# Second score group moved behind the first transposes, and VectorE's first turned copy between the two maxima

## The chip, the cores and the metric

The kernel runs on 1 core of one Trainium2 chip. The metric is the device time of one execution in microseconds (us); a median of several executions stands for a kernel, and one execution of it was recorded by the hardware profiler. The engines are TensorE (PE in the rows; its weight loads are PEld), VectorE (DVE), ScalarE (ACT), GpSimd (POOL) and SyncE (SP).

## The reference, cut to what matters

One decoder layer on x of 2 x 256 x 256 (batch, tokens, width): self-attention, cross attention to a context of 2 x 512 x 64, and a mixture of experts with a shared expert, each followed by a residual sum and a layer norm. The change lies in the cross attention:

```python
kv_rope = kv_c * cos[None] + _rotate_half(kv_c) * sin[None]
q_r = jnp.einsum('bshq,hqr->bhsr', q_big, W_qr)
k_r = jnp.einsum('bld,hdr->bhlr', kv_rope, W_kr)
scores = jnp.einsum('bhsr,bhlr->bhsl', q_r, k_r)
attn = jax.nn.softmax(scores, axis=-1)
ctx_c = jnp.einsum('bhsl,bld->bhsd', attn, kv_rope)
```

There are 16 heads, 256 query tokens and 512 context rows in each of the 2 batches. The kernel folds the weights of a head into one matrix M before the queries and one matrix U behind the context product.

## The kernel before, in words

The program is written engine by engine: each engine has its own list of instructions, in the order of the Python loops, and semaphores tie the lists together. Nothing reorders them, so an instruction that waits holds all that stands behind it on its engine.

The cross attention goes through 16 units (`NUNIT`), one for each batch and pair of heads: unit n has batch n // 8 and pair n % 8. The work of a unit is spread over three turns of the loop over n. For unit n the steps are:

- `query(n)` (TensorE) makes the queries of both heads from M; ScalarE (`query_out`) and VectorE (`query_lo`) split them in a high and a low part.
- `xscores(n, qt)` (TensorE), for the query tiles qt = 0 and 1 of 128 rows each: six matmuls, three terms of the split by two heads, into PSUM banks 2 qt and 2 qt + 1. The two heads lie on the two halves of the partitions and use tiles of 64 rows.
- `xmax(n, qt)` (VectorE) takes the negated row maxima of both heads at once; `xexp(n, qt)` (ScalarE) makes the exponentials and their sums; `xrecip(n, qt)` (VectorE) the reciprocals of the sums; `normalised(n, qt)` (GpSimd) the products.
- `probs_T(n, qt, hh)` (TensorE) turns the probabilities of head hh with four transposes, into bank 4 for head 0 and bank 5 for head 1. `turned(n, qt)` copies bank 4 on ScalarE and bank 5 on VectorE; there is one such buffer for each head, so the next transposes wait for both copies.
- `xpv(n)` (TensorE) multiplies with the context, 16 matmuls on tiles of 64 columns; `context_out(n)` copies the result.

In turn n TensorE works on the scores of unit n, the transposes of unit n - 1, the product of unit n - 2 and the query of unit n + 2. Turn 0 also holds the self-attention's last product, sum (`attn_sum`) and the last M (`last_M`); turns 2 and 3 the self-attention's projections (`attn_proj`), turns 10 and 11 output projections of batch 0 (`out_proj`). On VectorE turn 0 has the self-attention's last reciprocal behind the maxima, turn 14 begins with the routing of batch 0's tokens (`routing(0)`) and ends with two scaled inputs of experts (`scaled`).

The second maximum's results are used by `xexp(n, 1)`; on ScalarE `turned(n - 1, 1)` stands behind that.

Of the kernel before, what the change touches and what calls it, by code (L numbers as in the profile page):

```python
# [47 lines left out]
def decoder_layer(nc, f1, f1b, f2, f3, x_rows, wo_pad, wa, wb, wm, wu, kvb, w13, w2, shw, out):  # L48
    stack = ExitStack()
    with stack:  # L50
# [359 lines left out]
        def _(pe):  # L410
            def bank(k):
                return ps[:, k, :]
# [98 lines left out]
            def attn_pv(i):  # L511
                b, gg = i // NG, i % NG
                pe.wait_ge(exp_sb, 2 * i + 2)
                if i == 0:
                    pe.wait_ge(v_sb, 2)
                    pe.wait_ge(k_sb, 4)
                else:
                    pe.wait_ge(rcp_sb, i)
                for kc in range(2):
                    for hh in range(4):  # L520
                        mm = pe.matmul(ps[32 * hh:32 * hh + 32, 4, 0:SEQ], V1[:, 2 * b + kc, 4 * gg + hh, :],  # L521
                                       probs[:, i % 2, hh, kc * SEQ:(kc + 1) * SEQ], start=(kc == 0), stop=(kc == 1),
                                       tile_position=(0, 32 * hh))
                mm.then_inc(pv_done, 1)

            def attn_sum(i):
                b, gg = i // NG, i % NG
                pe.wait_ge(ct_sb, i + 1)
                pe.matmul(ps[:, 4, SEQ:2 * SEQ], sel, CT[:, gg, b * SEQ:(b + 1) * SEQ], start=True, stop=True).then_inc(sum_ps, 1)  # L529
# [16 lines left out]
            def normed_T(k, src, t, bank_no):  # L546

                pe.wait_ge(norm_sb[k], t + 1)
                for c in range(2):
                    mm = pe.transpose(ps[:, bank_no, c * P:(c + 1) * P], src[:, t, c * P:(c + 1) * P], ident)  # L550
                mm.then_inc(nT_ps[k], 1)
# [74 lines left out]
            def last_M():  # L626
                pe.wait_ge(MT_out, NPAIR)
                pe.wait_ge(nT_sb[0], 2)
                for cc in range(2):
                    mm = pe.transpose(ps[:, 7, cc * P:(cc + 1) * P], MT_sb[:, cc * P:(cc + 1) * P], ident)  # L630
                mm.then_inc(bu_ps, 1)
# [48 lines left out]
            def xscores(n, qt):  # L680

                b, s = n // NPAIR, n % NQ
                if qt == 0:
                    pe.wait_ge(xq_sb, n + 1)
                    pe.wait_ge(xqlo_sb, n + 1)
                if n == 0 and qt == 0:
                    pe.wait_ge(max_sb, 2 * NGRP)
                    pe.wait_ge(kvT_sb, 2)
                    pe.wait_ge(kvlo_sb, 2)
                if n == 0 and qt == 1:  # L690
                    pe.wait_ge(exp_sb, 2 * NGRP)
                if n >= 1:
                    pe.wait_ge(xexp_sb, 4 * (n - 1) + 2 * qt + 2)
                terms = ((Qhi, kvT_hi), (Qhi, kvT_lo), (Qlo, kvT_hi))
                for i, (q, k) in enumerate(terms):
                    for hh in range(2):
                        rows = slice(DC * hh, DC * hh + DC)
                        mm = pe.matmul(bank(2 * qt + hh), q[rows, s, qt * P:(qt + 1) * P], k[rows, b * LK:(b + 1) * LK],  # L698
                                       start=(i == 0), stop=(i == 2), tile_position=(DC * hh, 0))
                mm.then_inc(xs_ps, 1)  # L700

            def probs_T(n, qt, hh):

                if n == 0 and qt == 0:
                    if hh == 0:
                        pe.wait_ge(rcp_sb, NGRP)
                    else:
                        pe.wait_ge(U_out, NPAIR)
                else:
                    pe.wait_ge((xT_act, xT_dve)[hh], 2 * n + qt)  # L710
                if n == NUNIT - 1 and qt == 1:
                    pe.wait_ge(xlast_sb, hh + 1)
                else:
                    pe.wait_ge(xnorm_sb, 4 * n + 2 * qt + hh + 1)
                for kc in range(NKC):
                    mm = pe.transpose(ps[:, 4 + hh, kc * P:(kc + 1) * P], Pq[:, n % 2, qt, hh, kc * P:(kc + 1) * P], ident)  # L716
                mm.then_inc(xT_ps, 1)
# [103 lines left out]
            for n in range(NUNIT):  # L821
                for r in range(4):
                    if n == 0 and r == 0:
                        attn_pv(NGRP - 1)
                    if n == 0 and r == 1:
                        attn_sum(NGRP - 1)
                        last_M()
                    if r == 0:
                        xscores(n, 0)
                        xscores(n, 1)  # L830
                    if n >= 1 and r in (1, 3):
                        for hh in range(2):
                            probs_T(n - 1, r // 2, hh)
                    if n >= 2 and r == 2:
                        xpv(n - 2)
                    if r == 3 and n + 2 < NUNIT:
                        query(n + 2)

                    if n in (2, 3) and r == 0:
                        attn_proj(n)  # L840
                    if n == 5 and r in (1, 3):
                        if r == 1:
                            pe.wait_ge(r_sb[0], NT)
                        else:
                            pe.wait_ge(nT_sb[0], 3)
                        normed_T(0, x1, 2 + r // 2, 7)
                    if n == NE + 2:
                        out_proj(0, 2 * r)
                        out_proj(0, 2 * r + 1)
                    if n == NE + 3 and r >= 1:  # L850
                        for p in range(3 * (r - 1), min(3 * r, NPAIR)):
                            out_proj(1, p)
                    if n == NE + 4 and r == 3:
                        pe.wait_ge(r_sb[1], 2)
                        normed_T(1, x2, 0, 7)
                    if n == NE + 5 and r == 1:
                        pe.wait_ge(nT_sb[1], 1)
                        normed_T(1, x2, 1, 7)
                    if n == NE + 5 and r == 3:
                        gate_scores(0, ps[:, 7, 0:SEQ])  # L860
# [229 lines left out]
        def _(dve):  # L1090
# [119 lines left out]
            def xmax(n, qt):  # L1210
                dve.wait_ge(xs_ps, 2 * n + qt + 1)
                v.tensor_reduce(xmneg[:, n % 2, qt, :], ps[:, 2 * qt:2 * qt + 2, :], AX.X, ALU.max,  # L1212
                                negate=True).then_inc(xmax_sb, 1)

            def turned(n, qt):
                dve.wait_ge(xT_ps, 4 * n + 2 * qt + 2)
                if n == 0:
                    dve.wait_ge(pv_done, NGRP)
                if n >= 2:
                    dve.wait_ge(xpv_done, n - 1)  # L1220
                v.tensor_copy(probs[:, n % 2, :, SEQ + qt * P:SEQ + (qt + 1) * P],  # L1221
                              ps[:, 5, :].rearrange("p (k q) -> p k q", k=NKC)).then_inc(xT_dve, 1)
# [45 lines left out]
            for n in range(NUNIT):  # L1268
                if n == NPAIR + 3:
                    norm_stats(1, 0, ps[:, 7, 0:SEQ], x1)  # L1270
                if n == NPAIR + 6:
                    routing(0)
                xmax(n, 0)
                xmax(n, 1)
                if n == 0:
                    reciprocals(NGRP - 1)
                if n >= 1:
                    turned(n - 1, 0)
                xrecip(n, 0)
                if n >= 2:  # L1280
                    context_out(n - 2)
                if n == NPAIR + 4:
                    norm_apply(1, 0, x2)
                    norm_stats(1, 1, ps[:, 7, 0:SEQ], x1)
                if n in (4, 5):
                    norm_apply(0, n - 2, x1)
                if n >= 1:
                    turned(n - 1, 1)
                xrecip(n, 1)
                if n + 2 < NUNIT:  # L1290
                    query_lo(n + 2)
                if n == NPAIR + 6:
                    scaled(0, 0)
                    scaled(0, 1)
                if n == NPAIR + 4:
                    norm_apply(1, 1, x2)
                if n in (2, 3):
                    norm_stats(0, n, ps[:, 7, (n % 2) * D:(n % 2) * D + D], x_nat)
            n = NUNIT - 1
# [146 lines left out]
```

## Time and profile before

| what | value |
|---|---|
| median of 3 executions | 238.9 us (238.66 to 252.04) |
| profiled execution | 239.55 us, of which the span 237.8 us |
| TensorE busy | 219.3 us, 92% of the span |
| VectorE busy | 156.3 us, 66% |
| ScalarE busy | 122.5 us, 52% |
| GpSimd busy | 111.4 us, 47% |
| the chain of waits, by engine | TensorE 78%, VectorE 12%, ScalarE 3%, GpSimd 3% |

The span runs from the first to the last instruction that the profiler recorded; the time has 1.75 us more around it. Busy shares are means over the whole span. The chain of waits is followed back from the last instruction, at each step to what released it, or to the instruction before it on its engine. In the rows a line such as L698 is a line of the kernel, "x2" counts instructions, and a bracket at the end gives the idle time of the engine before the instruction and what ended it.

### The profile page before, as it was taken

How to read it: one execution, taken by the hardware profiler on the slowest of the kernel's cores; microseconds unless marked ns; L12 is line 12 of the kernel's file. 1: busy time of each engine (PE TensorE's matmuls, PEld its weight loads, DVE VectorE, ACT ScalarE, POOL GpSimd, SP SyncE). 2: the span in 40 equal slices, each digit the busy share in tenths (PEclk: the TensorE clock that was granted, in tenths of full speed). 3: DMA queues.
4: the chain of work that ended last, by engine and by line, in shares of the span. 5: the costliest groups of instructions: out<-in, count | busy, mean ns of one | idle time of the engine just before them, and what ended most of it. 6: DMA issues, size and time to landing. Idle time of an engine off the chain costs nothing.

```text
span 237.8 us, 4644 instructions
## 1 busy us (share of the span) xinstructions
PE 219.3 (92%) x1728; PEld 150.6 (63%) x1730; DVE 156.3 (66%) x270; ACT 122.5 (52%) x298; POOL 111.4 (47%) x148
## 2 busy tenths in 40 slices
PE   7999999999899869999999999999999969967990
PEld 2755566556665547776776677767775647856770
DVE  2277476666753766659867777374989984458554
ACT  2514555665255563467666664651773462275580
POOL 4296950111220395746656666454563665216202
PEclk9999999999999999999999999999999999999998
DMA  6999700000002770000000000000000000000011
GB/s 228 420 403 407 310 3 0 3 1 3 1 3 68 124 145 0 3 0 0 0 4 0 3 0 3 1 0 3 0 0 0 4 0 3 0 0 0 3 45 44
DMA packets 4341, 13.28 MB, mean 56 GB/s; under 512 B 480, under 2 KB 992, under 8 KB 4192
## 3 DMA queue, kind: packets, MB, share of 16 engines
q1 hardware_dynamic: 3888, 10.90, 12.0%
q0 software_dynamic: 288, 1.57, 3.6%
q10 hardware_dynamic: 144, 0.52, 0.6%
q8 instruction: 14, 0.23, 0.4%
q14 instruction: 7, 0.06, 0.1%
HBM read 14.04 MB, written 0.52 MB: 61 GB/s over the span
## 4 chain that ended last, share of the span: by engine, by line
PE 78%; DVE 12%; ACT 3%; POOL 3%; issue 3%; POOLq 0%; DVEq 0%
PE ps L716 11%; PE ps L729 11%; PE ps L698 8%; PE ps L473 6%; PE ps L677 6%; PE ps L743 5%; PE ps L542 3%; PE ps L521 3%; PE ps L800 3%; PE ps L433 2%; DVE xmneg L1212 2%; DVE xs L1263 2%; PE ps L488 2%; PE ps L623 2%; PE ps L529 2%
## 5 line engine op out<-in xcount | busy, mean ns | idle before, releaser
L368 POOL TENSOR_TENSOR Pq<-Pq,xrcp 128x512 f32<-128x512 f32 x62 | 63.1, 1046 | 44.0 <-DVE xrcp L1226 43.8
L1002 ACT ACTIVATE Pq<-ps,xmneg 128x512 f32<-128x512 f32 x64 | 43.1, 691 | 4.5 <-DVE xmneg L1212 4.5
L716 PE MATMUL ps<-f_sb,Pq 128*128 128x128 f32 x256 | 35.4, 279 | 4.4 <-DVE probs L1221 2.8
L1212 DVE TENSOR_REDUCE xmneg<-ps 128x2 f32<-128x1024 f32 x32 | 37.5, 1215 | 2.6 <-PE ps L698 2.3
L1011 ACT ACTIVATE probs<-ps 128x512 f32<-128x512 f32 x32 | 19.4, 605 | 37.9 <-PE ps L716 37.9
L716 PEld LDWEIGHTS ps<-f_sb,Pq 128*128 128x128 f32 x256 | 27.8, 141 | 15.6 <-issue 11.1
L729 PE MATMUL ps<-probs,kv_dup 128*64 128x256 f32 x256 | 31.2, 385 | 0.1
L1221 DVE COPY probs<-ps 128x512 f32<-128x512 f32 x32 | 22.0, 687 | 13.5 <-PE ps L716 13.5
L942 ACT ACTIVATE probs<-ps 128x1024 f32<-128x1024 f32 x16 | 16.4, 1024 | 21.0 <-PE ps L488 21.0
L337 POOL TENSOR_TENSOR CN<-CT,rcp 128x256 f32<-128x256 f32 x8 | 5.8, 728 | 39.6 <-DVE rcp L1140 32.9
L1109 DVE TENSOR_REDUCE mpad<-ps 128x4 f32<-128x1024 f32 x16 | 19.4, 1210 | 7.3 <-PE ps L473 7.1
L729 PEld LDWEIGHTS ps<-probs,kv_dup 128*64 128x64 f32 x256 | 17.1, 136 | 10.3 <-issue 3.0
L1140 DVE RECIPROCAL rcp<-ps 128x256 f32<-128x256 f32 x8 | 14.0, 1756 | 8.1 <-PE ps L529 8.1
L473 PE MATMUL ps<-QK 17*128 17x256 f32 x128 | 18.1, 400 | 0.4 <-DVE mpad L1109 0.2
L488 PE MATMUL ps<-QK 17*128 17x256 f32 x128 | 18.1, 400 | 0.0
L677 PE MATMUL ps<-x1T,M_sb 128*128 128x256 f32 x64 | 16.4, 381 | 0.2 <-issue 0.2
L743 PE MATMUL ps<-U_sb,ctxn 128*128 128x256 f32 x64 | 16.0, 386 | 0.0
L698 PE MATMUL ps<-kvT_hi,Qhi 64*128 64x512 f32 x64 | 14.4, 446 | 1.3 <-ACT Pq L1002 1.3
L473 PEld LDWEIGHTS ps<-QK 17*128 17x128 f32 x128 | 11.1, 184 | 4.6 <-issue 4.5
L1002 ACT ACTIVATION_READ_ACCUMULATOR Pq<-ps,xmneg 128x1 f32 x64 | 13.5, 211 | 0.0
L341 POOL TENSOR_TENSOR rstd<-mv,eps_col 128x1 f32<-128x1 f32 x12 | 2.4, 202 | 23.2 <-DVE mv L1153 23.2
L743 PEld LDWEIGHTS ps<-U_sb,ctxn 128*128 128x128 f32 x64 | 11.4, 190 | 2.7 <-issue 1.5
(133 smaller groups left out, 377.3 us busy)
## 6 DMA issues: line engine op xcount, KB each, us to landing
wu_sb<-in_wu SPq DMA_DIRECT2D x4, 640.0 KB, 11.4
wm_sb<-in_wm SPq DMA_DIRECT2D x4, 512.0 KB, 12.2
wb_sb<-in_wb SPq DMA_DIRECT2D x4, 384.0 KB, 10.3
wa_sb<-in_wa SPq DMA_DIRECT2D x4, 256.0 KB, 9.8
w13T<-in_w POOLq DMA_DIRECT2D x1, 1024.0 KB, 8.3
f_sb<-in_f ACTq DMA_DIRECT2D x1, 512.0 KB, 4.7
kvb_sb<-in_kvb SPq DMA_DIRECT2D x1, 512.0 KB, 7.7
x_nat<-in_x_rows SPq DMA_DIRECT2D x1, 512.0 KB, 15.6
```

What stands on the lines that cost most here:

```text
L368: g.tensor_tensor(Pq[:, n % 2, qt, hh, :], Pq[:, n % 2, qt, hh, :], xrcp[:, n % 2, qt, hh:hh + 1].broadcast_to([P, LK]), ALU.mult).then_in ...
L473: mx = pe.matmul(ps[:, k, s * SEQ:(s + 1) * SEQ], QK[rows, 1, gg, b * SEQ + s * P:b * SEQ + (s + 1) * P], QK[rows, 0, gg, b * SEQ:(b + 1) ...
L488: ex = pe.matmul(ps[:, 2 + k, s * SEQ:(s + 1) * SEQ], QK[rows, 0, g2, b2 * SEQ + s * P:b2 * SEQ + (s + 1) * P], QK[rows, 1, g2, b2 * SEQ:( ...
L677: mm = pe.matmul(ps[:, query_bank(n), 0:SEQ], M_sb[:, c, p, :], x1T[:, c, b * SEQ:(b + 1) * SEQ], start=(c == 0), stop=(c == 1))
L698: mm = pe.matmul(bank(2 * qt + hh), q[rows, s, qt * P:(qt + 1) * P], k[rows, b * LK:(b + 1) * LK], start=(i == 0), stop=(i == 2), tile_pos ...
L716: mm = pe.transpose(ps[:, 4 + hh, kc * P:(kc + 1) * P], Pq[:, n % 2, qt, hh, kc * P:(kc + 1) * P], ident)
L729: mm = pe.matmul(ps[DC * hh:DC * hh + DC, 6, 0:SEQ], kv_dup[:, NKC * b + kc, 0, :], probs[:, n % 2, kc, hh * SEQ:(hh + 1) * SEQ], start=(k ...
L743: mm = pe.matmul(o, ctxn[:, p, t * P:(t + 1) * P], U_sb[:, p, :], start=(p == 0), stop=(p == NPAIR - 1))
L1002: a.activation(Pq[:, n % 2, qt, hh, :], ps[:, 2 * qt + hh, :], ACT.Exp, bias=xmneg[:, n % 2, qt, hh:hh + 1], accum_out=xsums[:, n % 2, qt, ...
L1011: a.activation(probs[:, n % 2, :, qt * P:(qt + 1) * P], ps[:, 4, :].rearrange("p (k q) -> p k q", k=NKC), ACT.Copy).then_inc(xT_act, 1)
L1212: v.tensor_reduce(xmneg[:, n % 2, qt, :], ps[:, 2 * qt:2 * qt + 2, :], AX.X, ALU.max, negate=True).then_inc(xmax_sb, 1)
L1221: v.tensor_copy(probs[:, n % 2, :, SEQ + qt * P:SEQ + (qt + 1) * P], ps[:, 5, :].rearrange("p (k q) -> p k q", k=NKC)).then_inc(xT_dve, 1)
```

## The change

On TensorE `xscores(n, 1)` no longer follows `xscores(n, 0)` directly; it stands behind the two calls of `probs_T(n - 1, 0, hh)`. In turn 0, which has no such transposes, it comes behind `attn_sum` and `last_M`; in turns 2 and 3 behind `attn_proj` too, and in turn 10 behind the first two output projections. On VectorE `turned(n - 1, 0)` stands between `xmax(n, 0)` and `xmax(n, 1)`, no longer behind both. Instructions, sizes, buffers and semaphore counts stay as they are.

```diff
@@ tensor engine @@
                     if r == 0:
                         xscores(n, 0)
-                        xscores(n, 1)
                     if n >= 1 and r in (1, 3):
                         for hh in range(2):
                             probs_T(n - 1, r // 2, hh)
+                    if r == 1:
+                        xscores(n, 1)
                     if n >= 2 and r == 2:
                         xpv(n - 2)
@@ vector engine @@
                 xmax(n, 0)
+                if n >= 1:
+                    turned(n - 1, 0)
                 xmax(n, 1)
                 if n == 0:
                     reciprocals(NGRP - 1)
-                if n >= 1:
-                    turned(n - 1, 0)
                 xrecip(n, 0)
```

## Rows read from the trace of the kernel before

**Rows 1.** Stretches: from:to us, length, busy us (instructions) by engine, granted clock, DMA.
```profile
78.20:88.25 10.05, 7.12 (x48) 4.53 (x45) 7.75 (x10) 6.06 (x17) 6.01 (x10) 1.00 0.86 159
88.25:178.00 89.75, 89.75 (x644) 65.06 (x644) 63.67 (x114) 52.68 (x142) 53.21 (x58) 1.00 0.00 1
178.00:194.00 16.00, 13.12 (x100) 8.93 (x101) 14.61 (x28) 8.26 (x23) 8.14 (x9) 1.00 0.01 2
194.00:204.00 10.00, 10.00 (x69) 7.69 (x69) 4.14 (x9) 1.96 (x4) 5.36 (x9) 1.00 0.01 2
```
**Rows 2.** Chain of waits, units 0 and 1: start us, length us, engine, line.
```profile
80.30 1.22 DVE xmneg L1212
...
84.07 4.05 POOL Pq L368 x4
```
**Rows 3.** Chain of waits, units 14 and 15.
```profile
177.85 0.81 PE ps L754 x8
...
193.32 0.50 ACT probs L1011
...
193.86 1.95 PE ps L729 x16
```
**Rows 4.** TensorE in order of time, unit 9: start us, duration us, instruction.
```profile
138.37 0.50 PE L698 MATMUL ps<-kvT_hi,Qhi 64*128 64x512 f32 x2
...
139.64 0.40 PE L698 MATMUL ps<-kvT_hi,Qlo 64*128 64x512 f32 x2
139.97 1.09 PE L716 MATMUL ps<-f_sb,Pq 128*128 128x128 f32 x8
140.99 1.95 PE L729 MATMUL ps<-probs,kv_dup 128*64 128x256 f32 x16
...
144.76 0.50 PE L698 MATMUL ps<-kvT_hi,Qhi 64*128 64x512 f32 x2
```
**Rows 5.** TensorE in order of time, units 0 and 1.
```profile
79.74 0.70 PE L529 MATMUL ps<-CT,f_sb 128*128 128x256 f32 x2
80.28 0.38 PE L630 MATMUL ps<-f_sb,MT_sb 128*128 128x128 f32 x2
...
83.81 0.50 PE L698 MATMUL ps<-kvT_hi,Qhi 64*128 64x512 f32 x2 [0.29 <-ACT Pq L1002]
84.14 0.40 PE L698 MATMUL ps<-kvT_lo,Qhi 64*128 64x512 f32 x2
84.38 0.39 PE L698 MATMUL ps<-kvT_hi,Qlo 64*128 64x512 f32 x2
```
**Rows 6.** All engines in order of time, units 14 and 15.
```profile
183.99 0.68 DVE L1221 COPY probs<-ps 128x512 f32<-128x512 f32 x1
...
184.59 0.15 DVE L1226 RECIPROCAL xrcp<-xsums 128x2 f32<-128x2 f32 x1
...
184.73 0.65 PE L716 MATMUL ps<-f_sb,Pq 128*128 128x128 f32 x4 [1.00 <-DVE probs L1221]
...
185.31 0.50 PE L698 MATMUL ps<-kvT_hi,Qhi 64*128 64x512 f32 x2
...
186.10 3.27 DVE L1263 TENSOR_SCALAR xs<-x,gsc 128x256 bf16<-128x256 f32 x4
...
189.29 2.34 DVE L1212 TENSOR_REDUCE xmneg<-ps 128x2 f32<-128x1024 f32 x2
...
191.88 0.68 ACT L1002 ACTIVATE Pq<-ps,xmneg 128x512 f32<-128x512 f32 x1
...
192.28 0.66 PE L716 MATMUL ps<-f_sb,Pq 128*128 128x128 f32 x4 [1.82 <-DVE probs L1221]
```
**Rows 7.** VectorE and ScalarE in order of time, unit 9.
```profile
139.38 2.35 DVE L1212 TENSOR_REDUCE xmneg<-ps 128x2 f32<-128x1024 f32 x2
...
142.48 0.70 ACT L1002 ACTIVATE Pq<-ps,xmneg 128x512 f32<-128x512 f32 x1
...
143.80 0.62 ACT L1011 ACTIVATE probs<-ps 128x512 f32<-128x512 f32 x1
```

## The prediction

> **What bounds the kernel now.** I first read the table by stretches [rows 1], to see where TensorE is idle at all, because the change moves work on TensorE and on VectorE only. From 88.25 to 178.00 us, which are the cross units 1 (its last transposes) to 13, TensorE is busy 89.75 of 89.75 us at a granted clock of 1.00: whatever is added to its list there is added to the time, and ending a wait of another engine wins nothing. In 78.20 to 88.25 it is busy 7.12 of 10.05 us, in 178.00 to 194.00 it is busy 13.12 of 16.00, and after that 10.00 of 10.00 again. Only the two middling stretches have waits that could be taken out, and for these I read the chain of waits.
>
> The first of them is a chain that TensorE isn't on: the second maximum from 80.30 us, behind it the attention's last reciprocal and product, and from 84.07 four normalisations on GpSimd, which release the transposes of unit 0 [rows 2]. The late one runs from the gate's scores (TensorE, to 178.66) through VectorE's routing, maxima and first scaled inputs and ScalarE's exponentials of unit 15 to ScalarE's copy behind these at 193.32, and only then to the product of unit 14 at 193.86 [rows 3].
>
> Short names: S0 and S1 are the score groups of the two query tiles (six matmuls each), T0 and T1 the two transpose groups of the unit before (eight each), V the product with the context, Q the next query. A unit was S0 S1 T0 V T1 Q and becomes S0 T0 S1 V T1 Q. No DMA moves, and GpSimd's, ScalarE's and SyncE's lists keep their order; a moved step issues six matmuls, or one copy, and no more.
>
> **TensorE in the dense stretch.** The instructions stay; what changes is the number of borders between groups. In unit 9 the twelve score matmuls go from 138.37 to 139.97, 1.60 us [rows 4]. Inside, a pair follows the last by 0.24 us (84.14 to 84.38), but the second pair of a group starts 0.33 us after the first (83.81 to 84.14) [rows 5], and the transposes start 0.33 us after the last pair (139.64 to 139.97) [rows 4]. A group of three pairs on its own thus takes 0.33 + 0.24 + 0.33 = 0.90 us, and two of them 1.80 where the undivided twelve took 1.60: **+0.20 us in each unit**. This takes the border from transposes to scores as no dearer than the one from transposes to V that it replaces: eight transposes to V take 1.02 us [rows 4], four to scores 0.58 (184.73 to 185.31) [rows 6]; the four between these two differ by 0.44, so one step is 0.11 and either border 0.14. What no row shows is the border from scores to V. Ends: 0.10 if it is free (only the slow second pair is paid twice), 0.30 if it costs 0.10 more than that from scores to transposes. A gain is excluded, as no idle time of TensorE lies in these units. I take 0.20, by the row nearest in kind. Units 2 to 13 are dense: 12 x 0.20 = **2.40 us** (1.2 to 3.6).
>
> The row shows 0.33 us at a change of group where 0.24 is the rhythm. The Trainium skill, page "TensorEngine Tiling (Array Packing)", section "Key Properties", says that a change of tiling mode, as against a change of tile, drains TensorE; the scores use tiles of 64 rows, V tiles of 64 columns, transposes and queries the whole array. By that rule a unit goes from four mode changes to five, which speaks against this change; at 0.09 us a drain, by that row, it would be 12 x 0.09 = 1.1 us and a time of 241.0. The trace agrees on the sign, and shows the slow second pair on top of it.
>
> **Does a new wait arise there?** Counted from the start of S0: T0 now starts at 0.90 (was 1.60) and is done near 2.0, S1 starts at 1.92 and is done near 2.9, V starts at 2.82 (was 2.62). VectorE's maxima start at 1.01 (139.38) and take 1.17 each [rows 7]: the first to 2.2, the copy after it (its transposes are done) to 2.85, the second maximum from 2.9 to 4.1. ScalarE's copy of T0, ahead of the first exponentials on its list, follows T0 to about 1.6; the exponentials then start with the first maximum at 2.2 and end at 3.5. The second ones start at 4.1, where they started before (142.48), and the copy behind them ends at 6.05 as before (143.80 and 0.62) [rows 7]. The next T0 wants it at 6.6 + 0.9 = 7.5: 1.4 us of cover. Queued behind T0's waits (on GpSimd and on both copies) stands now S1, and behind VectorE's copy the second maximum. I cost these at nothing; without the cover each unit would pay the excess.
>
> **The start.** In unit 0 S1 now follows the attention's last sum and the last M. These take 0.92 us from 79.74 to M's end at 80.66 [rows 5], and start 0.70 sooner (the three pairs that stood before them), near 79.04. S1 starts 0.07 before their end, as groups do here, at 79.9, and ends at 79.9 + 0.33 + 0.24 + 0.39 = 80.86. The second maximum, at 80.30 so far [rows 2], begins at 80.91: **+0.61 us** for the reciprocal, GpSimd and the transposes of unit 0. ScalarE's copy of M comes sooner, which is off this chain. In unit 1 S1 stands among transposes that GpSimd paces 1.0 us apart; the last of these waits for GpSimd until 88.86 all the same. VectorE's second maximum of unit 1 ends 0.9 us later for it, hidden by the attention's projection that units 2 and 3 have between S0 and T0. Ends 0.5 (no slow second pair) to 0.8 (S1 holds the last transposes of unit 0 by 0.2).
>
> **The late stretch.** Here the change does what one would hope: the second half of T1 waited 1.00 us in unit 14 and 1.82 in unit 15 for VectorE's first copy [rows 6], and that copy comes one maximum sooner. But this stretch doesn't wait for TensorE. The second maximum ends one copy later, 0.60 us (183.99 to 184.59). In unit 14 its exponentials, VectorE's next reciprocal and the scaled inputs follow; I pass nothing of that on, since the scaled inputs run in step with GpSimd's normalisations, which start when they did (3.27 us for four) [rows 6]; 0.4 if two thirds passed. In unit 15 the maxima start at 189.29: 1.17, a copy of 0.60 and 1.17 give 192.23, where the second exponentials began at 191.88, kept by ScalarE [rows 6]: +0.35. ScalarE's copy behind them, and V of unit 14 which waits for it, come **+0.35 us** later (0.3 to 0.8). The 2.82 us before T1 turn into a longer wait before that V.
>
> **Sum.** 2.40 + 0.61 + 0.35 = 3.36 us. The profiled execution took 239.55 us (span 237.8 and 1.75 around it), so one like it would take 242.9; it stands 0.65 above the median of 238.9, and the median goes to **242.3** (+1.4%). All low ends give 238.9 + 1.2 + 0.5 + 0.3 = 240.9, all high ends 238.9 + 3.6 + 0.8 + 0.8 = 244.1.
>
> **Rivals.** *The late waits are won and stay won.* If V of unit 14 were released by T1 and not by ScalarE's copy, 2.82 us come back in place of the 0.35 lost: 238.9 + 2.40 + 0.61 - 2.82 = 239.1, no change; if the borders cost nothing either, 236.7, faster by 0.9%. For it: these are TensorE's two named waits of this stretch. Against: the chain stands on ScalarE right up to that V [rows 3]. It decides at whether the second exponentials of unit 15 start before 191.88, counted as before from the gate's scores. *The border from scores to V is dear.* At 0.30 to 0.40 us a unit, 3.6 to 4.8, the time is 243.5 to 244.7. For it: each group uses its own part of the array, and no row shows the pair; against: the borders that rows show cost about 0.1. *The moved copy blocks the second maximum.* VectorE's copy waits for T0 with the maximum behind it. T0 is done 0.2 us before VectorE is free; were it 0.5 late in each unit, the second exponentials would move by 0.3, inside the 1.4 us of cover, and the time would be the forecast's own.
>
> **Chances.** The forecast (the third rival with it) 0.72, from 240.9 to 243.5; the dear border 0.14; the late waits won 0.10 at 239.1 and 0.04 at 236.7. The range is 240.0 to 244.2: it leaves out the waits won and some of the dear border. A measurement of this kernel can tell about 2% (4.8 us) from no change. Faster by more needs 234.1, which no case reaches: 0.02. Slower by more begins at 243.7, most of the dear border and little else: 0.15. Within: 0.83.
>
> **What would show it.** A unit of the dense stretch (S0 to the next S0) at 6.59 us where it is 6.39 (138.37 to 144.76) [rows 4], with 0.90 from the start of S1 to that of V, and TensorE still without idle time; the second maximum of unit 0 0.6 us later; no wait at the second half of T1 in units 14 and 15, and ScalarE's second exponentials of unit 15 right behind VectorE's second maximum. The prediction is wrong if a unit stays at 6.39, if TensorE waits within one, or if V of unit 14 comes less than the present 15.2 us after the gate's scores.

## The result, and the profile after

The changed kernel takes 246.0 us (median of 4 executions, 245.62 to 246.43) against 238.99 us beside it: a ratio of 1.030, 95% interval [1.028, 1.032]. It is slower by 3%, 7.0 us, where 242.3 was forecast and the range ended at 244.2. Ratios here and below leave out the few executions that ran over 10 us longer at a lower mean granted clock (252.04 us of before, beside 238.66 to 239.08), while medians take in all. The sign of every term of the sum was right; the sum was less than half of what came.

The profiled execution after took 245.62 us, span 243.9 (237.8 before). Three starts of score groups cut the span into the parts of the sum: S0 of unit 0, S0 of unit 2 and S0 of unit 14, then V of unit 14. Before they lie at 78.15, 89.67, 178.57 and 193.86 us, after at 77.49, 91.83, 184.24 and 199.93.

| stretch | predicted | before | after | difference |
|---|---|---|---|---|
| S0 of unit 0 to S0 of unit 2 (start) | +0.61 | 11.52 | 14.34 | +2.82 |
| S0 of unit 2 to S0 of unit 14 (dense) | +2.40 | 88.90 | 92.41 | +3.51 |
| S0 of unit 14 to V of unit 14 (late) | +0.35 | 15.29 | 15.69 | +0.40 |
| V of unit 14 to the end | 0 | 43.94 | 43.97 | +0.03 |
| sum | +3.36 | | | +6.76 |

The span grew by 6.1 only, because this execution reached unit 0 earlier by 0.66. Kernels below that change nothing ahead of unit 0 reach it between 77.25 and 78.32, so that is no effect of the change.

Where to look first is the page's line of the granted clock. Before it holds nothing but nines up to the last slice; after, one slice near 90 us has a 5.

```profile
PEclk9999999999999959999999999999999999999997
```

The table by stretches, with the columns of [rows 1] (the granted clock is the third number from the end), shows the place in stretches of 2 us and then the whole start, the dense stretch and the late one.

```profile
82.00:84.00 2.00, 0.30 (x4) 0.00 (x0) 1.96 (x5) 1.21 (x5) 0.73 (x1) 1.00 1.07 225
84.00:86.00 2.00, 0.80 (x4) 0.71 (x4) 0.80 (x1) 0.00 (x0) 1.99 (x2) 0.59 0.98 197
86.00:88.00 2.00, 2.00 (x10) 1.41 (x10) 0.68 (x1) 1.68 (x4) 2.00 (x3) 0.50 0.36 70
88.00:90.00 2.00, 2.00 (x11) 1.35 (x9) 1.11 (x2) 0.26 (x2) 0.05 (x1) 0.50 0.04 8
90.00:92.00 2.00, 2.00 (x10) 1.55 (x10) 1.05 (x4) 1.84 (x6) 1.72 (x2) 0.70 0.00 0
...
77.49:91.83 14.34, 11.35 (x57) 7.62 (x53) 8.60 (x12) 7.54 (x21) 7.49 (x11) 0.76 0.60 111
91.83:184.24 92.41, 92.03 (x641) 63.68 (x640) 63.29 (x113) 53.96 (x138) 53.14 (x58) 1.00 0.00 1
184.24:199.93 15.69, 12.99 (x93) 8.21 (x92) 14.27 (x28) 8.14 (x21) 7.33 (x8) 1.00 0.01 2
```

TensorE is nearly idle in 82 to 84 us at a clock of 1.00 (2.4 GHz); after that it is busy all of the time from 86 to 92 us, but at 0.50 (1.2 GHz) for four of these six. A busy share of 2.00 of 2.00 here is not work at full speed. In the dense stretch the clock is 1.00 again, and TensorE is idle for 92.41 - 92.03 = 0.38 us, which was 0 before.

The chain of waits of after has, at the same place as [rows 2], VectorE's last reciprocal, the first normalisation, and then TensorE and no longer GpSimd:

```profile
81.37 1.75 DVE rcp L1141
84.01 1.05 POOL Pq L368
85.20 2.08 PE ps L716 x8
```

TensorE in order of time, units 0 and 1, to be set beside [rows 5]:

```profile
81.89 0.41 PE L698 MATMUL ps<-kvT_hi,Qlo 64*128 64x512 f32 x2
85.20 2.08 PE L716 MATMUL ps<-f_sb,Pq 128*128 128x128 f32 x8 [2.89 <-POOL Pq L368]
87.21 0.80 PE L698 MATMUL ps<-kvT_hi,Qhi 64*128 64x512 f32 x2
...
88.79 1.97 PE L716 MATMUL ps<-f_sb,Pq 128*128 128x128 f32 x8
...
91.83 0.50 PE L698 MATMUL ps<-kvT_hi,Qhi 64*128 64x512 f32 x2
```

S0 of unit 1 ends, and then TensorE waits 2.89 us in one piece for the first normalisation. Before, S1 of unit 1 stood inside this wait (at 83.81 in [rows 5]), and the transposes came four at a time, each four behind one normalisation of GpSimd, as these lines of before show:

```profile
82.56 0.50 PE L698 MATMUL ps<-kvT_hi,Qhi 64*128 64x512 f32 x2 [1.04 <-ACT Pq L1002]
...
85.25 0.63 PE L716 MATMUL ps<-f_sb,Pq 128*128 128x128 f32 x4 [0.49 <-POOL Pq L368]
86.25 0.63 PE L716 MATMUL ps<-f_sb,Pq 128*128 128x128 f32 x4 [0.37 <-POOL Pq L368]
```

Now S1 stands behind the first eight transposes, T0. When TensorE resumes at 85.20, eight transposes take 2.08 us where they take 1.09 in [rows 4], and the first score pair takes 0.80 for 0.50. Full speed is back with S0 of unit 2.

The dense stretch: unit 9, to be set beside [rows 4].

```profile
142.49 0.50 PE L698 MATMUL ps<-kvT_hi,Qhi 64*128 64x512 f32 x2
...
143.39 1.09 PE L716 MATMUL ps<-f_sb,Pq 128*128 128x128 f32 x8
144.41 0.50 PE L698 MATMUL ps<-kvT_hi,Qhi 64*128 64x512 f32 x2
...
145.31 1.95 PE L729 MATMUL ps<-probs,kv_dup 128*64 128x256 f32 x16
...
149.07 0.50 PE L698 MATMUL ps<-kvT_hi,Qhi 64*128 64x512 f32 x2
```

S0 takes 0.90, the transposes 1.02, S1 0.90, and the unit 6.58 for the 6.39 of [rows 4]: as forecast. But not every unit is so. From S0 to S0, units 2, 4, 6, 7, 8, 9 and 12 grew by 0.19 to 0.20, 1.36 in all; units 5, 10, 11 and 13 by 0.35, 0.40, 0.40 and 0.36, 1.51 in all; unit 3 by 0.64. Their lists in order of time show why, here one line of unit 3 and three of unit 5:

```profile
101.51 1.99 PE L542 MATMUL ps<-WoPT,CN 128*128 128x256 f32 x8 [0.38 <-DVE resid L1150]
...
117.47 0.50 PE L698 MATMUL ps<-kvT_hi,Qhi 64*128 64x512 f32 x2
...
118.38 0.44 PE L550 MATMUL ps<-f_sb,x 128*128 128x128 f32 x2
118.74 1.95 PE L729 MATMUL ps<-probs,kv_dup 128*64 128x256 f32 x16
```

In unit 3 the attention's projection (L542) now stands right behind S0, too early for VectorE's residual sum: that is the whole 0.38 us of idle time. In unit 5 two transposes of normalised tokens (L550), which followed the transposes T0 in the same full-array form, now stand between S1 and V: two borders more, not one. The output projections in units 10 and 11 and the second set of token transposes in unit 13 are placed likewise.

The late stretch, all engines in order of time, to be set beside [rows 6]:

```profile
188.95 1.09 PE L716 MATMUL ps<-f_sb,Pq 128*128 128x128 f32 x8
...
192.38 1.09 PE L716 MATMUL ps<-f_sb,Pq 128*128 128x128 f32 x8 [1.15 <-ACT probs L1012]
...
196.19 1.30 PE L716 MATMUL ps<-f_sb,Pq 128*128 128x128 f32 x8
...
196.71 1.21 DVE L1213 TENSOR_REDUCE xmneg<-ps 128x2 f32<-128x1024 f32 x1
...
197.94 0.69 ACT L1003 ACTIVATE Pq<-ps,xmneg 128x512 f32<-128x512 f32 x1 [0.28 <-DVE xmneg L1213]
...
199.29 0.59 ACT L1012 ACTIVATE probs<-ps 128x512 f32<-128x512 f32 x1
...
199.93 1.95 PE L729 MATMUL ps<-probs,kv_dup 128*64 128x256 f32 x16 [1.02 <-ACT probs L1012]
```

Both waits of T1 for VectorE are gone: the groups at 188.95 and 196.19 are whole, eight in one piece. ScalarE's second exponentials of unit 15 start 0.28 us after they became free, released by VectorE's second maximum, and V of unit 14 waits 1.02 us for ScalarE's copy behind them. Another wait for ScalarE's copy, 1.15 us, stands ahead of the T0 that follows S0 of unit 15 (192.38). By the table TensorE is idle for 15.69 - 12.99 = 2.70 us of this stretch, where it was 2.88 before (12.41 busy of 15.29): the waits moved and hardly shrank, and TensorE's busy time grew by 0.58.

### The profile page after: what moved, and what is told of

The parts are those of the page before. It is cut to its first block, busy times and chain, and to the rows that moved or that the text cites. A ratio compares the mean times of both kernels' runs of the same rounds, so it can differ in the third digit from the quotient of the medians.

```text
span 243.9 us, 4644 instructions
## 1 busy us (share of the span) xinstructions
PE 225.1 (92%) x1728; PEld 151.2 (62%) x1730; DVE 156.3 (64%) x270; ACT 125.1 (51%) x298; POOL 111.5 (46%) x148
## 4 chain that ended last, share of the span: by engine, by line
PE 79%; DVE 12%; ACT 3%; issue 3%; POOL 1%; POOLq 0%; DVEq 0%; ACTq 0%
PE ps L716 12%; PE ps L729 11%; PE ps L698 10%; PE ps L473 6%; PE ps L677 6%; PE ps L743 5%; PE ps L542 3%; PE ps L521 3%; PE ps L800 3%; DVE xs L1264 3%; PE ps L433 2%; PE ps L529 2%; PE ps L488 2%; DVE xmneg L1213 2%; PE ps L623 2%
## 5 line engine op out<-in xcount | busy, mean ns | idle before, releaser
L1213 DVE TENSOR_REDUCE xmneg<-ps 128x2 f32<-128x1024 f32 x32 | 39.0, 1219 | 5.2 <-PE ps L698 4.3
L716 PE MATMUL ps<-f_sb,Pq 128*128 128x128 f32 x256 | 36.7, 288 | 4.0 <-POOL Pq L368 2.9
L716 PEld LDWEIGHTS ps<-f_sb,Pq 128*128 128x128 f32 x256 | 29.1, 145 | 15.3 <-issue 12.9
L698 PE MATMUL ps<-kvT_hi,Qhi 64*128 64x512 f32 x64 | 16.3, 505 | 0.3 <-ACT Pq L1003 0.2
L698 PE MATMUL ps<-kvT_lo,Qhi 64*128 64x512 f32 x64 | 13.0, 401 | 0.0
```

## The experiments

### The start: what costs 2.2 us more than GpSimd's delay

The theory after the comparison is that the long wait lets TensorE's clock fall. The rival is that the moved group itself, standing among the transposes, takes the time.

**e4_warm_unit1**: the changed kernel with ten matmuls that no result uses (ones by ones, 512 columns) in unit 1 ahead of T0, to fill the wait. The profile recorded nine of the ten.

```diff
                     if r == 0:
                         xscores(n, 0)
+                        if n == 1:
+                            pe.wait_ge(M_out, NPAIR)
+                            keep_warm(10, 7)
```

> The changed kernel with ten dummy matmuls of 512 columns (about 2.2 us of TensorE's work, results unused) in unit 1 between the first score group and the transposes that wait for GpSimd; the second score group stays behind these. Theory (the fall of the clock costs 2.2 us): granted clock 1.00 there, 243.8. Rival (the second score group's late place in unit 1 costs it at any clock): 245.5 to 246.0, with the clock full.

Measured: 243.48 us, ratio to before 1.0185 [1.0162, 1.0207], so 2.5 us less than the change though it has more work. The filler stands in the wait, and behind it the transposes follow GpSimd's pace at full speed:

```profile
82.72 2.11 PE L433 MATMUL ps<-ones_b 128*128 128x512 bf16 x9 [0.16 <-issue]
85.46 0.63 PE L716 MATMUL ps<-f_sb,Pq 128*128 128x128 f32 x4 [0.63 <-POOL Pq L368]
...
87.01 0.50 PE L698 MATMUL ps<-kvT_hi,Qhi 64*128 64x512 f32 x2
...
89.88 0.50 PE L698 MATMUL ps<-kvT_hi,Qhi 64*128 64x512 f32 x2
```

From S0 of unit 0 (77.75) to S0 of unit 2 (89.88) it is 12.13 us = 11.52 + 0.61, the predicted start to a hundredth, with S1 still behind the transposes. The other stretches are as in the change (92.41 and 15.70). So at full clock the group's place costs nothing; with the fall of the clock the start takes 14.34 - 12.13 = 2.21 us more.

**e3_unit1_back**: the changed kernel, but unit 1 has its old order on TensorE.

```diff
                     if r == 0:
                         xscores(n, 0)
+                        if n == 1:
+                            xscores(n, 1)
...
-                    if r == 1:
+                    if r == 1 and n != 1:
                         xscores(n, 1)
```

> The changed kernel with unit 1 alone in the old order on TensorE, so that its second score group fills the wait for GpSimd. Theory (TensorE's idle time of 2.9 us before the transposes of unit 0 lets its clock fall, and that costs 2.2 us): full clock throughout, 246.0 - 2.2 = 243.8. Rival (the loss of the start comes from the order in unit 0, or from VectorE): 245.5 to 246.0.

Measured: 244.22 us, 1.0218 [1.0191, 1.0246]; the start takes 12.26 us (78.23 to 90.49). The time came back, but the clock didn't stay up, against the expectation. One line of TensorE's list, from its trace:

```profile
85.95 3.75 PE L716 MATMUL ps<-f_sb,Pq 128*128 128x128 f32 x16 [1.25 <-POOL Pq L368]
```

In 86 to 88 us its granted clock is 0.50 too. The sixteen transposes ran in one piece, mostly at half clock, and took 3.58 us up to the query at 89.53, about what GpSimd's pace made of them before (from 85.25 to the query at 88.71: 3.46). So half the clock was nearly free here (12.26 for 12.13), where another engine would have set the same pace. In the change S1 stands between the transpose groups, and its 1.58 us at half clock (87.21 to 88.79) come on top. Neither S1's place nor a fall of the clock was dear alone, then; both together were. The fall in e3 was the shorter one (0.70 in 88 to 90 us, where the change has 0.50), and it came with unit 1 in its old order on TensorE, unit 0 still in the new one.

**e9_unit1_only**: the kernel before, with the changed order in unit 1 alone.

```diff
                         xscores(n, 0)
-                        xscores(n, 1)
+                        if n != 1:
+                            xscores(n, 1)
...
+                    if n == 1 and r == 1:
+                        xscores(n, 1)
```

and VectorE's copy between the maxima in turn 1 alone.

> The kernel before, with the changed order (TensorE's groups and VectorE's moved copy) in unit 1 alone; every other unit is as before. Theory (in unit 1 the second tile's scores no longer break TensorE's wait for GpSimd's normalization, the wait of some 2.9 us lets the granted clock fall to half, and that costs some 2.2 us): the run shows slices of the granted clock under 9 near 85 us, the first two units take some 13.7 us from the first scores of unit 0 to those of unit 2 (11.52 before, 14.34 with the whole change, less unit 0's 0.61), every plain unit is 6.39 us, and the time is 238.9 + 2.2 = 241.1 us. Rival (the clock falls for what came ahead of it, the longer unit 0, or for the many borders of the rest, and not for this one wait): the clock stays at its height, the first two units take some 11.6 us, and the time is 239.0 to 239.3 us.

Measured: 241.49 us, 1.0074 [1.0046, 1.0103] beside 239.23 for before, so 1.8 us (1.1 to 2.5) by the ratio for this one unit. The stretch from S0 of unit 0 to S0 of unit 2 takes 14.29 us in the profiled execution (the longest of its nine, 242.38), more than the expected 13.7; all plain units are 6.38 to 6.40. The table by stretches and TensorE's list show the fall again:

```profile
86.00:88.00 2.00, 1.80 (x9) 1.27 (x10) 0.55 (x1) 1.84 (x5) 2.00 (x3) 0.50 0.74 147
```

```profile
85.33 0.80 PE L716 MATMUL ps<-f_sb,Pq 128*128 128x128 f32 x4 [1.71 <-POOL Pq L368]
```

Here the wait ahead of the transposes was 1.71 us, with one of 1.04 ahead of S0. So unit 1's new order is enough for the fall, without unit 0's and without the borders; a single wait of 2.9 us is not needed for it. The mean granted clock that is on record for every execution bears this out: 0.981 to 0.983 in seven of the nine, as in all four of the change (0.981), and 0.988 or more in each of the twelve of before taken beside them.

**e1_scores_only**: TensorE's half of the change alone; VectorE keeps its list.

```diff
                         xscores(n, 0)
-                        xscores(n, 1)
...
+                    if r == 1:
+                        xscores(n, 1)
```

> Only the score groups are moved on TensorE; VectorE keeps both maxima together. Theory (borders, and a fall of TensorE's clock in unit 1): nearly all of the loss stays, since both hang on the scores alone: 245.6 us, units of 6.59 us, a granted clock near 0.5 from 85 to 91 us, and only the 0.4 us of the late stretch comes back. Rival (the later second maximum on VectorE makes the loss): 240 to 242.

Measured: 247.07 us, 1.0335 [1.0305, 1.0365], 1.5 above the expectation. The start takes 16.05 us (77.73 to 93.78), 1.71 more than with both halves, since VectorE's copy of T0 stands behind a second maximum that now waits for S1, and T1 waits for the copy:

```profile
91.03 1.11 PE L716 MATMUL ps<-f_sb,Pq 128*128 128x128 f32 x4 [0.88 <-DVE probs L1222]
```

The clock stays low for that long, up to S0 of unit 2 (0.79 us for its first pair). The late stretch is 15.08, 0.61 less than with both halves. Thus, beside TensorE's half, VectorE's half is worth 1.7 in unit 1 and costs 0.6 late.

### The dense stretch: is it the borders?

**e5_extras_first**: e4 with the projections, token transposes and output projections put between T0 and S1 in units 2, 3, 5, 10, 11 and 13, so that units 5, 10, 11 and 13 have one border more than before and not two, and the projection of unit 3 comes later.

```diff
-                    if r == 1:
-                        xscores(n, 1)
...
-                    if n in (2, 3) and r == 0:
+                    if n in (2, 3) and r == 1:
                         attn_proj(n)
...
+                    if r == 1 and n != NE + 5:
+                        xscores(n, 1)
...
                         normed_T(1, x2, 1, 7)
+                        xscores(n, 1)
```

The last lines are those of unit 13 (`NE + 5`).

> The last kernel (the change with ten dummy matmuls in unit 1), with the full-array extras of units 2, 3, 5, 10, 11 and 13 (attention projections, turned inputs, output projections) between the transposes and the second score group, where they were on either side of that group before. Theory (a border between a score group and full-array work costs, and the projection of unit 3 came before its bank was read): these six units lose 1.15 us less, 243.5 - 1.15 = 242.3. Rival (these units lose by their dependencies and not by borders): 243.2 to 243.5.

Measured: 243.0 us, 1.0164 [1.0141, 1.0186], short of the expectation by 0.7. Units 3, 5, 10 and 11 gave back 0.50, 0.15, 0.19 and 0.22, as wanted; unit 13 gave back nothing (7.75 both times), though its token transposes now follow T0:

```profile
176.49 0.41 PE L550 MATMUL ps<-f_sb,x 128*128 128x128 f32 x2
```

They start 1.05 us after T0 (175.44), where those of unit 5 do after 0.93. VectorE's normalised tokens, which they read, are ready only at 176.34, so a short wait for them probably took what the border gave; the trace marks none there, and this isn't tested. And unit 2 took 8.81 for 8.35, because its T0, without the projection ahead of it, comes too soon for ScalarE's copy:

```profile
91.85 1.09 PE L716 MATMUL ps<-f_sb,Pq 128*128 128x128 f32 x8 [0.43 <-ACT probs L1016]
```

So the second border is shown in units 5, 10 and 11, not in unit 13, and so is the wait of unit 3; a wait of 0.43 in unit 2 took the place of the one removed.

**e6_dummy_between** and **e7_dummy_beside**: the kernel before with one small matmul (ones by ones, 128 columns, bf16, whole array; its result isn't used) in each of units 2 to 13. In e6 it stands between S0 and S1, in e7 behind S1, next to the transposes.

```diff
                         xscores(n, 0)
+                        if 2 <= n < 14:                       # e6
+                            pe.wait_ge(xT_act, 2 * n - 2)
+                            pe.matmul(ps[:, 4, 0:P], ones_b[:, 0:P], ones_b[:, 0:P], start=True, stop=True)
                         xscores(n, 1)
```

> The kernel before, with one dummy matmul (128 columns, full array, result unused) between the two score groups of units 2 to 13. Nothing else is moved, so no step changes its place against any other. Theory (dividing the twelve score matmuls costs 0.20 us a unit, whatever divides them): 12 x (0.20 + 0.06 for the matmul itself) = 3.1, 242.1 us. Rival (the division is free, and the units lose because the second score group comes later): 12 x 0.06 = 0.7, 239.7.

> The kernel before, with the same dummy matmul in the same units, but behind both score groups and right ahead of the transposes, which use the full array too. Theory (only the border costs): the matmul's own 0.06 us, 12 x 0.06 = 0.7, 239.7. Rival (a matmul with a wait of its own costs 0.2 anywhere): 242.

Measured: e6 242.95 us, 1.0154 [1.0128, 1.0181]; e7 239.32 us, 1.001 [0.999, 1.003]. Plain units are 6.74 in e6 and 6.40 to 6.41 in e7. One unit of e6 and, below it, the same matmul in e7:

```profile
140.68 0.50 PE L698 MATMUL ps<-kvT_hi,Qhi 64*128 64x512 f32 x2
...
141.58 0.23 PE L832 MATMUL ps<-ones_b 128*128 128x128 bf16 x1
141.74 0.50 PE L698 MATMUL ps<-kvT_hi,Qhi 64*128 64x512 f32 x2
142.08 0.40 PE L698 MATMUL ps<-kvT_lo,Qhi 64*128 64x512 f32 x2
```

```profile
139.19 0.23 PE L833 MATMUL ps<-ones_b 128*128 128x128 bf16 x1
139.26 1.04 PE L716 MATMUL ps<-f_sb,Pq 128*128 128x128 f32 x8
```

The same matmul costs 0.02 us a unit beside the transposes and 0.35 between the score groups. Most of the 0.35 is thus the price of the place, of dividing the scores by a full-array matmul: two borders and a second slow pair (141.74 to 142.08, 0.34). How much of the 0.16 from the matmul to S1 (141.58 to 141.74) is its own work, the run doesn't tell. Unit 5 of the change, which has two borders more and no added work, pays 0.35 too. e6 was expected 0.85 lower, since a division was taken at the change's price of one border.

### The late stretch: what bounds it?

**e2_copy_only**, and the same kernel once more as **e2b_copy_look**: VectorE's half of the change alone.

```diff
                 xmax(n, 0)
+                if n >= 1:
+                    turned(n - 1, 0)
                 xmax(n, 1)
...
-                if n >= 1:
-                    turned(n - 1, 0)
```

> Only VectorE's first copy is moved between the maxima; TensorE keeps both score groups together. Theory: units of 6.39 us, full clock, and only the late stretch is longer by 0.4 us: 239.4. Rival (the later second maximum makes the loss): 243 or more.

> The kernel of VectorE's half alone once more, for a profile with the granted clock at its height. Theory: the late copy into row halves of unit 14 no longer waits behind both maxima, so TensorE's wait of 1.00 us ahead of the first transposes of unit 15 shrinks by up to the maximum's 1.2 us, while the second maximum's scaled sums come later by the copy, so the stretch from the scores of unit 14 to its outputs stays within 0.6 us of the 15.29 us of before; unit 0 loses 0.6 us to the later second maximum. Time 239.4 to 240.1 us. Rival (the moved copy costs in every unit): plain units above 6.39 us by 0.05 or more.

Measured: e2 240.04 us, 1.0033 [1.0017, 1.0049], above the 239.4 expected; the rows are those of e2b (239.95 us, one execution). Its start takes 11.52 us, as before: the expected 0.6 of unit 0 was an error, as turn 0 has no such copy. Plain units are 6.38 to 6.40, so the copy costs nothing there; unit 13 takes 0.14 more than before, for a cause that no run looked at. The late stretch takes 15.70 us, the change's own 15.69:

```profile
191.17 0.66 PE L716 MATMUL ps<-f_sb,Pq 128*128 128x128 f32 x4 [0.50 <-DVE probs L1221]
...
194.27 1.95 PE L729 MATMUL ps<-probs,kv_dup 128*64 128x256 f32 x16 [1.02 <-ACT probs L1011]
```

So VectorE's half alone makes the whole loss of 0.40: the second wait at T1 falls from 1.82 to 0.50, and V waits 1.02 for ScalarE's copy instead.

**e8_scaled_later**: the kernel before, with the two scaled inputs that VectorE makes in turn 14 moved behind its last copy of transposes. It tests directly that this stretch waits for VectorE's list and not for TensorE's order.

```diff
-                if n == NPAIR + 6:
-                    scaled(0, 0)
-                    scaled(0, 1)
...
             turned(n, 0)
             turned(n, 1)
+            scaled(0, 0)
+            scaled(0, 1)
             scaled(0, 2)
```

> The kernel before, with VectorE's first two scaled inputs taken from the end of unit 14 to behind its last copy of unit 15. Theory (the late stretch waits for VectorE's list and not for TensorE): the maxima of unit 15 start 3 us sooner, the wait of 1.82 us before the transposes goes, and so does most of the wait before the product of unit 14: 239.0 - 2.2 = 236.8. Rival (TensorE's list bounds this stretch, or the scaled inputs are missed later): 239.0 or more.

Measured: 236.89 us, 0.990 [0.988, 0.992]: faster than both kernels. From its trace, VectorE's maxima of unit 15, T1 of unit 14, ScalarE's copy and V:

```profile
185.69 2.35 DVE L1212 TENSOR_REDUCE xmneg<-ps 128x2 f32<-128x1024 f32 x2
...
189.17 1.09 PE L716 MATMUL ps<-f_sb,Pq 128*128 128x128 f32 x8
...
190.11 0.62 ACT L1011 ACTIVATE probs<-ps 128x512 f32<-128x512 f32 x1
...
191.09 1.95 PE L729 MATMUL ps<-probs,kv_dup 128*64 128x256 f32 x16
```

S0 of unit 14 (177.94) to V takes 13.15 us for 15.29: 2.14 won. The maxima start 7.75 us after that S0; before it was 10.72 (178.57 to the 189.29 of [rows 6]). T1 of unit 14 no longer waits in its middle (that of unit 13, before it, still does, for 1.00), and V no longer follows a late ScalarE. The four instructions of the scaled inputs that took 3.27 us in [rows 6] are done later, beside TensorE's work, at hardly any cost to the end (44.01 us from V on, for 43.94).

## Why the prediction was wrong

**The start: the step that failed.** The prediction put it that S1 of unit 1 "stands among transposes that GpSimd paces 1.0 us apart; the last of these waits for GpSimd until 88.86 all the same." GpSimd did as predicted: its normalisations start 6.52 us after S0 of unit 0, where they started 5.92 after it, +0.60 for +0.61. The transposes were not paced by it. TensorE resumed at half its clock and was itself the bound until S0 of unit 2, 2.21 us more. The prediction read a granted clock of 1.00 in every row and treated it as given, though it took S1 out of a TensorE that was idle in this very stretch (7.12 busy of 10.05 in [rows 1]); it asked who waits for the moved group, not what the group's absence does to the engine that stays without work. e4 shows the clock as the cause (filler in the wait: 12.13 us), e9 that unit 1's order is enough for a fall, e3 that a fall without S1 among the transposes costs 0.13. The bounds of 0.5 to 0.8 didn't hold it because no row of before shows a low clock.

The Trainium skill, page "TensorE: Matmul & The Clock Gate", section "Part 1: The HAM clock gate (the "warmup" mystery)", says that the array's clock has a half-rate and a full-rate state and that activity of TensorE releases the throttle. The trace agrees: 1.00, then 0.50 behind the idle stretch of 82 to 85 us, then 1.00 again under work.

**The borders: the price was right, the count was not.** Of the 0.20 us, 0.195 came, in seven of the twelve units: 0.10 from the slow second pair and 0.095 from the border. "+0.20 us in each unit" was wrong for units 5, 10, 11 and 13, whose extra full-array groups had lain next to the transposes and now lie between S1 and V. They paid 1.51 us instead of 0.80; e5 gave this excess back in units 5, 10 and 11, not in unit 13. The code names these groups; the sum left them out.

The Trainium skill, page "TensorEngine Tiling (Array Packing)", section "Key Properties", says that a change of tiling mode drains TensorE. The trace agrees: a plain unit has one change more and pays 0.095 us for it beside the slow pair, and units 5, 10, 11 and 13 have two more and pay more.

**The new wait.** "I cost these at nothing" covered the waits on copies, and those did stay away in the dense stretch. The wait that came, 0.38 us at unit 3's projection and 0.64 for that unit in all, is one that the prediction had used as cover ("hidden by the attention's projection") without asking what the projection itself waits for. In unit 2 that cover held: e5, which takes it away, has a wait of 0.43.

**The late stretch.** +0.40 for +0.35, by the mechanism given: the waits at T1 go, the second exponentials are released by VectorE's second maximum, 13.70 us after S0 of unit 14 for 13.31 before, and V waits for ScalarE. Not as told is that the 2.82 us "turn into a longer wait before that V": V waits 1.02, and 1.15 stand ahead of T0. e2b shows that VectorE's half makes the loss alone, and e8 that VectorE's list sets it.

**The sum.** The misses are 2.21 (clock), 0.71 (second borders) and 0.44 (unit 3), 3.36 in all, by chance as much as the whole forecast; 0.05 late, 0.03 at the end and -0.04 for the plain borders bring this to the 3.40 by which 6.76 exceeds 3.36.

**The rivals.** The dear border gave the nearest time (243.5 to 244.7), but for a reason that didn't hold: the border from S1 to V is as dear as the others (0.33 us from the last pair in both). Of the late waits, those at T1 went, but no time came back with them. The moved copy held nothing back in the dense stretch, and in unit 1 it saved 1.7 us. The rival that was missing is a fall of the clock.

## What to carry to other kernels

Before moving work out of a stretch in which TensorE waits, look at what the remaining wait becomes: a group that only fills a wait was worth 2 us here, through the clock of what followed. When a group is moved, write out the order of every unit that has something extra, and count the changes of array form and the waits of what now comes sooner, rather than multiplying one unit's price. A wait on TensorE in a stretch that is bound elsewhere is won by shortening the list that ends it, as moving the two scaled inputs out of VectorE's way did (2.1 us).

## What the runs showed of the hardware that was not expected

In the profiled executions the granted clock fell behind waits of TensorE of 2.89 us (the change), of 1.04 and 1.71 (e9), and of 0.69 and 1.25 (e3); before, with waits of 1.04, 0.29, 0.49 and three of 0.37 at the same place, it stayed at 1.00. At the half level eight transposes took 2.08 us for 1.09 and a score pair 0.80 for 0.50. What exactly decides the fall is not settled by these runs, and it isn't the same in every execution: those of e9 spread from 240.14 to 242.38 us, with a mean granted clock of 0.988 and 0.989 in two and 0.981 to 0.983 in seven. The kernel before isn't free of it either: four of its twelve executions beside e9 took 240.09 to 240.33 us at a mean of 0.988 or 0.989, the other eight 238.54 to 239.37 at 0.994 or 0.995. None of these four was profiled, so where in them the clock was lower isn't shown. One small full-array matmul cost 0.35 us between two groups on half-height tiles and 0.02 beside a full-array group.
